# Third edge stage of a graph network: two gathers of each group issued behind its scatters, sum copies first in their step, first loads of the last stage at other times

## What was changed

Three edits. GpSimd's order of gathers moves by two: ahead of the scatters of group n it now issues gathers 4n+6 to 4n+9 (8 and 9 only for group 0), where it issued 4n+8 to 4n+11. The copies of a group's sums come at the start of the step on VectorE (in a function of its own) and as the third part of the step on ScalarE, before its split, where they were the last large part on either. SyncE's loads of the first eight slots of stage Z from `acc2` had awaited one landed group more each; now the first four await the splits of tiles 1 to 4 and the other four the landing of group 7.

```diff
             for s in range(len(Z.x)):
-                sp.wait_ge(added, 16 * (2 * ET + GROUP * (s + 1)))
+                if s < len(Z.x) // 2:
+                    sp.wait_ge(rows_lo, 2 * ET + s + 2)
+                else:
+                    sp.wait_ge(added, 16 * (2 * ET + GROUP * (GROUPS - 2)))
                 load_z_table(0, s)
...
             for n in range(GROUPS):
-                for q in range(GROUP):
-                    if GROUP * n + q + LEAD < EC:
-                        gather(Fp, GROUP * n + q + LEAD, acc2, WIDE)
+                for g in range(GROUP * n + LEAD - (PAIR if n > 0 else 0), GROUP * n + LEAD + PAIR):
+                    if g < EC:
+                        gather(Fp, g, acc2, WIDE)
                 pool.wait_ge(sums_s, 2 * (n + 1))
...
+            def group_sums(ep, i, k):
+
+                t0 = i * U + k
+                if ep is Fp and k % GROUP == GROUP - 1 and inside(t0, ep.tiles):
+
+                    n = i * PER_ROUND + k // GROUP
+                    w = k // GROUP % 2
+                    v.wait_ge(summed, t0 + 1)
+                    if not isinstance(n, int) or n >= 2:
+                        v.sem_inc(dve_turn, 1)
+                        v.wait_ge(added, 16 * (2 * ET + GROUP * (n - 1)))
+                        v.sem_inc(dve_turn, 1)
+                    for q in (1, 3):
+                        v.tensor_scalar(sum_msgs[w][:, q, 0:D], psZ[:, q, :], QUARTER, None, ALU.mult).then_inc(sums_v, 1)
+                    v.wait_ge(grouped, n + 1)
+                    if not isinstance(n, int):
+                        v.sem_inc(dve_turn, 1)
+                    v.tensor_reduce(sum_msgs[w][:, :, D], psS[:, w, 0:2 * GROUP].rearrange("p (t h) -> p t h", h=2),
+                                    AX_X, ALU.add).then_inc(sums_v, 1)
...
             def edge_step(ep, i, k):
                 layernorm = ep.ln0 is not None
                 a = i * U + k + 4
                 n = i * U + k + 3
+                group_sums(ep, i, k)
                 if layernorm and inside(n, ep.tiles):
```

More of the change, by code:

```diff
@@ L874, in edge_step @@
                 held = hold if not isinstance(i, int) else sc.wait_ge
+                if ep is Fp and k % GROUP == GROUP - 1 and inside(t0 := i * U + k, ep.tiles):
+                    n = i * PER_ROUND + k // GROUP
+                    held(summed, t0 + 1)
+                    if not isinstance(n, int) or n >= 2:
+                        held(added, 16 * (2 * ET + GROUP * (n - 1)))
+                    for q in (0, 2):
+                        sc.activation(sum_msgs[k // GROUP % 2][:, q, 0:D], psZ[:, q, :], ACT.Copy, scale=QUARTER)\
+                          .then_inc(sums_s, 1)
                 b = i * U + k + 2
@@ L907, in edge_step @@
                     std_unit(ep, a, (k + 4) % U, 1)
[L908 to L916, removed]
                 if ep is Bp and isinstance(i, int) and i == 0 and 0 <= k < KC:
@@ L1320, in edge_step @@
                      .then_inc(halved, 1)
[L1321 to L1336, removed]
                 if ep is Bp and isinstance(i, int) and i == 0 and 0 <= k < KC:
```

## The computation

```python
x = x + rel_graph_conv(...)          # two layers, first part
h = jnp.maximum(_layernorm(x), 0.0)
deg = segment_sum(ones, row)         # edges and one self loop per node
dis = rsqrt(deg); norm = dis[row] * dis[col]
g = h @ W.T + b
out = relu(segment_sum(norm[:, None] * g[row], col))
x = x + out
```

## Baseline

| | before |
|---|---|
| median of 3 runs, lowest, highest | 1407.57 us, 1407.05, 1409.6 |
| profiled execution, its own time and its span | 1407.34 us, 1405.4 us |
| busy over the span: PE, DVE, ACT, POOL | 1201.6, 993.6, 808.2, 850.4 us |
| busy from 1060 to 1080 us (stage F): PE, DVE, ACT, POOL | 12.73, 13.13, 12.47, 16.04 of 20 us |
| the same from 1160 to 1180 us (stage Z) | 20.00, 14.53, 16.81, 14.57 of 20 us |
| scatters of stage F (L738): first and last start | 1018.4, 1137.9 us |
| loads of `acc2` and `acc3` into the slots laid over `rel_w` | 60 of 516 KB, median 4.3 us to landing |

### One profiled run, no edit

How to read it: one execution, slowest core, us unless ns; L and a number is a source line. 1 busy time by engine, 2 the same in 40 slices (tenths; PEclk the granted TensorE clock), 3 DMA queues, 4 the chain that set the end, 5 groups by cost and what they waited for, 6 DMA issues and landing times.

```text
span 1405.4 us, 26185 instructions
## 1 busy us (share of the span) xinstructions
PE 1201.6 (85%) x6332; PEld 623.5 (44%) x6333; DVE 993.6 (71%) x2163; ACT 808.2 (58%) x1417; POOL 850.4 (61%) x725
## 2 busy tenths in 40 slices
PE   4988898898999866999999999999255539999997
PEld 4644444444444433545555444445022215555553
DVE  8888888887777622788888576665466617777774
ACT  3556666656666541444444355555365628888885
POOL 0144444443666634677777566664488747888886
PEclk9999999999999997999999999999687759999998
DMA  8766665677888765778877677776599975888872
GB/s 279 247 215 205 196 211 199 214 242 201 167 162 165 164 96 149 245 234 250 248 242 242 213 129 135 128 132 87 120 179 214 187 174 179 252 262 256 261 250 89
DMA packets 120983, 274.75 MB, mean 195 GB/s; under 512 B 12945, under 2 KB 12945, under 8 KB 120927
## 3 DMA queue, kind: packets, MB, share of 16 engines
q1 hardware_dynamic: 90462, 202.50, 45.3%
q0 software_dynamic: 30464, 71.58, 28.4%
HBM read 152.37 MB, written 121.66 MB: 195 GB/s over the span
## 4 chain that ended last, share of the span: by engine, by line
PE 41%; issue 16%; DMA 15%; DVE 11%; POOL 8%; ACT 6%; DVEq 1%; SPq 1%; ACTq 1%; POOLq 0%
PE psZ L1401 32%; DMA acc<-edge_ring,index 7%; DMA acc<-oring 4%; PE psT L1439 4%; DVE edge_ring L1186 3%; POOL acc L738 2%; POOL combined L654 2%; DMA xring<-acc,edge_ring 2%; PE psZ L1485 2%; POOL acc L629 2%; ACT edge_ring L808 2%; DVE oring L1260 2%; PE psT L1473 2%; ACT edge_ring L869 1%; PE psS L1389 1%
## 5 line engine op out<-in xcount | busy, mean ns | idle before, releaser
L1401 PE MATMUL psZ<-node_w,actT 128*128 128x512 f16 x2880 | 669.4, 383 | 24.0 <-DVE actT L1219 16.5
L1401 PEld LDWEIGHTS psZ<-node_w,actT 128*128 128x128 f16 x2880 | 281.2, 99 | 324.5 <-issue 29.6
L793 ACT ACTIVATE actT<-psT 128x512 f16<-128x512 f32 x336 | 199.2, 593 | 256.8 <-PE psT L1439 233.9
L1219 DVE TENSOR_TENSOR actT<-psT,actT 128x512 f16<-128x512 f32 x256 | 176.0, 687 | 199.6 <-ACT actT L793 199.3
L1401 PE MATMUL psZ<-rel_w,actT 128*128 x1152 | 266.0, 381 | 13.1 <-issue 6.8
L629 POOL DMA_INDIRECT acc<-edge_ring,index x96 | 158.0, 1646 | 143.1 <-ACT edge_ring L869 74.8
L1401 PEld LDWEIGHTS psZ<-rel_w,actT 128*128 128x128 f16 x1152 | 111.1, 98 | 131.2 <-issue 21.4
L654 POOL TENSOR_TENSOR combined<-edge_ring 128x512 f32<-128x512 f32 x64 | 81.2, 1269 | 118.1 <-DVE edge_ring L1186 118.1
L1186 DVE SCALAR_TENSOR_TENSOR edge_ring<-basis,comp,edge_ring 128x512 f32<-128x512 f32 x128 | 139.1, 1127 | 8.5 <-ACT edge_ring L808 8.2
L869 ACT ACTIVATE edge_ring<-psZ 128x512 f32<-128x512 f32 x96 | 57.3, 597 | 137.2 <-PE psZ L1485 72.7
L1509 PE MATMUL psZ<-combined,basis 128*128 128x512 f16 x160 | 53.8, 497 | 61.7 <-DVE combined L1312 45.3
(11 more groups left out here) (174 smaller groups left out, 1871.0 us busy)
## 6 DMA issues: line engine op xcount, KB each, us to landing
rel_w<-acc SPq DMA_DIRECT2D x60, 516.0 KB, 4.3
acc<-zeros SPq DMA_DIRECT2D x41, 516.0 KB, 4.8
acc<-oring SPq DMA_DIRECT2D x40, 516.0 KB, 5.5
acc<-oring SPq DMA_DIRECT2D x40, 512.0 KB, 2.8
xring<-acc SPq DMA_DIRECT2D x40, 512.0 KB
xring<-in_x SPq DMA_DIRECT2D x40, 448.0 KB
gring<-in_x SPq DMA_DIRECT2D x40, 448.0 KB
gring<-acc SPq DMA_DIRECT2D x20, 516.0 KB, 5.1
```

The costliest lines, as they stand in the source:

```text
L793: sc.activation(actT[:, k % 2, 0, :], psT[:, k % 2, :], ACT.Relu if pp is C else ACT.Copy)\
L1219: ins = v.tensor_tensor(actT[:, s, 1, :], psT[:, s, :], actT[:, s, 0, :], ALU.subtract)
L1401: last = pe.matmul(psZ[:, k % ZS, :], actT[:, s, part, c * P:(c + 1) * P], weights(half, c), start=(c == 0 and part == 0 and half == 0), s ...
```

## A guess before measuring

The prediction took GpSimd to bound the third edge stage. Its terms, 19.6 us for groups 1 to 7, plus 3.6 for group 8, less 1.7 for the first group, gave 21.5 us more: 1428.5 us, range 1416 to 1437.

## Timing with the edit

The kernel now needs 1.8% more time.

The changed kernel takes 1433.62 us (median of 6 runs, 1428.66 to 1439.37), the kernel before 1408.14 us (6 runs, 1407.05 to 1410.44). The ratio is 1.0177, 95% interval 1.0150 to 1.0205: 25.5 us slower. The profiled execution of the changed kernel took 1429.66 us, span 1427.9.

What follows compares the result with a forecast made beforehand.

Steps and rivals of the forecast that it cites:

- GpSimd was said to bound the stage before the change: Third edge stage: GpSimd, four gathers and four scatters a group, never idle beyond issue gaps, period 12.95 us.
- The new wait: Scatters of group n wait a whole round trip of gather 4n+6, now first after the scatters of group n-1.
- The size of the wait: Groups 1 to 7: 2.8 us more a group, 7 x 2.8 = 19.6 us.
- The distance from the first gather to the first scatter: Within a group's batch: about 8.1 us, where GpSimd alone needs 5.29.
- Group 8: Distance from the last scatter before it grows from 6.46 us to about 10, 3.6 us more.
- The first group: Third edge stage, first group: copying first saves about 1.7 us.
- The moved loads of the last stage: They leave the middle groups and come four at once beside group 8: zero, give or take 2 us.
- The way to the other side: Gather lands sooner without loads, copies in time, two last gathers hide in the landing gap: 1404 us; chance of faster 0.07.

## Looking back

### Why the change made the kernel slower, and where the prediction missed

The cause, shown: the change makes the scatters of groups 1 to 8 wait for a gather that is issued behind the scatters of the group before. The sums of group n are copied behind the step in which VectorE and ScalarE take tile 4n+6, and with two gathers moved, tile 4n+6 is the first one behind those scatters. GpSimd then issues four gathers (4.8 us where the timeline shows them) and stands until that gather has landed, been taken in, and the sums copied. The trace of the changed kernel has eight such waits, 33.5 us in all, and the period of a group is 16.26 us where it was 12.82. Three variants settle it. With the order of the gathers put back alone the kernel took 1406.93 us against 1407.32 before. With the order left as in the change, and the copies placed one step earlier, ahead of the wait for tile 4n+6, it took 1407.20 us. With one gather moved in place of two, so that tile 4n+6 is issued ahead of the scatters, it took 1406.82 us.

Point by point:

- GpSimd was said to bound the stage before the change, with no idle time but issue gaps: right. Those three kernels run at 12.8 to 13.0 us a group, the four gathers and four scatters and their gaps.
- The new wait was said to be for a whole round trip of one gather: right, and the three variants tell it from a cost of the order on the queue, since the second of them keeps that order and loses nothing. The kernel before with the order of the gathers changed alone, and so with the copies last in their step, took 1448.35 us in one run: one more step in the round trip, 1.8 us more a group.
- The size of the wait, forecast as 2.8 us a group, was the step that was off: it measured 3.44 (113.84 less 89.73 us, over seven), so this term came to 24.1 us and not 19.6. The distance from the first gather to the first scatter was put at 8.1 us from three durations: landing 4.9, rest of the step 1.7, copies and small sum 1.4; these add up to 8.0, not 8.1. It measured 8.73 on the mean of the seven. Landing (mean 4.94) and the rest were sized well. What the sum left out is the hand-over: from the end of VectorE's small sum to the start of the scatter the chain shows 0.76 us of "issue" each time, a stretch that it puts down to no instruction. The chain of the kernel before shows the like, between the landing of group 7's last scatter and the first scatter of group 8:

```profile
1119.54 0.71 issue
```

- Group 8, forecast 3.6 us more: measured 3.7. The first group, forecast 1.7 us sooner: measured 1.6.
- The moved loads of the last stage, put at zero: right in the changed kernel as far as the intervals tell, where putting the loads back gave 1432.64 us. With the sums in time they seem to cost something: the four that go out together fall beside group 8, and its last scatter lands after 7.22, 7.48 and 7.00 us in the three variants, after 5.70 before and 5.42 in the changed kernel. With the order of the gathers put back, group 9 comes 1.5 us later behind group 8 than before, and the seven periods are 1.4 us longer in all, for a reason that stays open; together they more than give back the 1.9 us that the first group gained there (ratio 1.0001). No run took the moved loads out of that kernel, so their share is read from traces and not isolated.
- The way to the other side was a kernel at 1404 us, with the sums in time and two gathers hidden behind group 7's scatters. The sums are in time in those three kernels, but they take 1407 us: the forecast counted about 2 us that are not there. The two gathers save no time: they used to stand ahead of group 0, where GpSimd waited 4.2 us for the sums anyway, and behind group 7 the landing of its scatters still bounds the wait. From group 7 to group 8 the kernel with the copies one step earlier took 12.56 us, before 12.14.

The 1428.5 us of the forecast and the 1433.62 measured differ by 5.1 us, for the most part by this hand-over: 3.44 less 2.8, 0.64 us over seven groups, is 4.5.

The Trainium skill, "DMA: Bandwidth & Descriptors", section "Anatomy of one DMA — SWDGE (gpsimd) path", gives a DMA issued by GpSimd a fixed part of about 2.0 us and its bytes at 436 GB/s; by that page a gather of 264 KB (128 rows of 2,064 bytes) would be estimated at 2.6 us. The traces do not agree for these row gathers: in the changed kernel 3.62 us for the second gather of the stage, 4.5 to 5.7 for the first one behind four scatters. Here the measurement decides; with the estimate of 2.6 us in place of 4.9 the new wait would have been sized at about half a microsecond a group.

### What to carry to other kernels

When one engine issues both transfers in and transfers out, ask of every transfer out which transfers in must have landed first, by program order as well as by data: where an engine takes its work in order, an operation that stands behind a wait depends on what that wait is for. Keep the last such transfer in ahead of the previous batch going out, or place the operation ahead of the wait. Either cost nothing here (1406.82 and 1407.20 us), and missing it by one tile put the scatters of groups 1 to 8 behind a round trip of 8.7 us, which made the period 3.4 us longer. Size a round trip with every hand-over in it, not with busy times alone.

### What the runs showed of the hardware

- A release from one engine to another was not free. From the end of VectorE's sum to the start of GpSimd's indirect scatter the chain shows 0.76 us in every batch of the changed kernel, and the same 0.76 in the kernel with the order alone changed.
- The first gather behind four scatters took 4.5 to 5.7 us to land in the changed kernel, and no less for GpSimd's standing idle behind its four gathers: mean 4.94 us over seven batches there, 4.56 to 4.99 in five batches before.
- Scatters landed later beside several loads. Where four loads of 516 KB went out within 2 us, the first of them 0.8 us ahead of group 8's first scatter, group 8's last scatter took 7.00 to 7.48 us to land (three kernels). In the other four it took 5.42 to 5.87 us: in three of them one load went out, 0.8 to 6.4 us ahead of that group, and in the changed kernel the four went out 3 to 5 us ahead of it. No run isolates the loads. The Trainium skill, "DMA: Bandwidth & Descriptors", section "SWDGE vs HWDGE vs iDMA", says that the two kinds feed different queues inside each engine, between which it takes turns; the longer landings are in line with that.
- TensorE's granted clock was lower in the changed kernel and did not set its pace: from 1040 to 1100 us it was 0.78 with 33.36 us busy before, and 0.68 with 27.85 us busy in the changed kernel, while the changed kernel's chain of waits from group 1 to group 8 has no piece of TensorE. With the order of the gathers put back it was 0.71 with 34.88 us busy, at the faster pace.
